# Softmax denominators of the main attention: reciprocal against exp of the negative log with a Newton step

**Trace summary.** How to read it: one execution, slowest core, us unless ns; L and a number is a source line. 1 busy time by engine, 2 the same in 40 slices (tenths; PEclk the granted TensorE clock), 3 DMA queues, 4 the chain that set the end, 5 groups by cost and what they waited for, 6 DMA issues and landing times.

```text
span 116.2 us, 2379 instructions; the slowest of 8 cores (114.7 to 116.2 us)
## 1 busy us (share of the span) xinstructions
PE 94.6 (81%) x753; PEld 68.2 (59%) x753; DVE 90.7 (78%) x197; ACT 67.5 (58%) x192; POOL 54.6 (47%) x55
## 2 busy tenths in 40 slices
PE   0019969889368599899999998697789999999991
PEld 0004324854237488677884954253567779979990
DVE  0477699994998974999987979999996988418922
ACT  4002425854786908636408999755989995293410
POOL 4280747589579403784001174695891030830200
PEclk9999999967999999999999999999999999999999
DMA  2999998256378300000000100030000010000002
GB/s 75 213 252 280 307 328 286 65 139 136 102 179 166 92 1 0 0 6 0 0 0 6 46 8 0 0 90 8 0 0 3 6 24 21 0 6 0 0 0 56
DMA packets 5198, 8.43 MB, mean 73 GB/s; under 512 B 855, under 2 KB 3551, under 8 KB 5087
## 3 DMA queue, kind: packets, MB, share of 16 engines
q1 hardware_dynamic: 5187, 8.29, 26.7%
HBM read 6.37 MB, written 0.85 MB: 62 GB/s over the span
## 4 chain that ended last, share of the span: by engine, by line
PE 50%; DVE 26%; ACT 8%; issue 8%; DMA 3%; POOL 3%; DVEq 0%; ACTq 0%; POOLq 0%
PE ps L1124 42%; DVE ss L968 5%; ACT pw L833 4%; DVE qk L1003 3%; PE ps L1213 3%; DVE rn L981 3%; DMA xtok<-in_x 3%; DVE qkn L990 3%; ACT sq L818 3%; DVE wmx L1023 2%; PE acc L1124 2%; PE ps L1186 2%; DVE pw L608 2%; POOL qk L536 1%; DVE vpe L889 1%
## 5 line engine op out<-in xcount | busy, mean ns | idle before, releaser
L1124 PE MATMUL ps<-Wf,xs 128*128 128x512 f32 x36 | 21.6, 710 | 3.2 <-DVE qkn L990 1.8
L551 POOL TENSOR_TENSOR rs<-qkn,rt 128x512 f32<-128x512 f32 x12 | 16.0, 1343 | 7.6 <-DVE qkn L990 4.7
L536 POOL TENSOR_TENSOR qk<-qk,rs 128x512 f32<-128x512 f32 x12 | 16.3, 1357 | 7.0 <-DVE qk L1003 7.0
L833 ACT ACTIVATE pw<-ps,wmx 128x128 f32<-128x128 f32 x40 | 14.1, 371 | 6.0 <-DVE wmx L1023 6.0
L818 ACT ACTIVATE sq<-ps 128x512 f32<-128x512 f32 x12 | 7.1, 597 | 11.4 <-PE ps L1124 11.3
L1124 PE MATMUL ps<-cb 128*128 128x128 bf16 (+2 forms) x58 | 12.7, 244 | 0.7 <-ACT bdq L812 0.7
L1003 DVE TENSOR_TENSOR qk<-qkn,rt 128x512 f32<-128x512 f32 x12 | 13.0, 1087 | 0.0
L1086 DVE TENSOR_REDUCE mmx<-ps 128x1 f32<-128x512 f32 (+2 forms) x20 | 11.5, 626 | 0.1
L1124 PEld LDWEIGHTS ps<-Wf,xs 128*128 128x128 f32 x36 | 6.8, 220 | 8.2 <-issue 8.1
L1124 PEld LDWEIGHTS ps<-kT,bdq 128*128 128x128 f32 x80 | 10.4, 191 | 2.0 <-issue 1.7
L1124 PE MATMUL ps<-kT,bdq 128*128 128x128 f32 x80 | 10.6, 276 | 1.0 <-ACT kT L752 1.0
(11 more groups left out here) (114 smaller groups left out, 214.7 us busy)
## 6 DMA issues: line engine op xcount, KB each, us to landing
lay<-in_layers SPq DMA_DIRECT2D x2, 789.0 KB, 10.0
ve<-va SPq DMA_DIRECT2D x8, 128.0 KB, 2.3
Wf<-in_wqkv SPq DMA_DIRECT2D x3, 256.0 KB, 5.7
Wf<-in_wqkv SPq DMA_DIRECT2D x1, 768.0 KB, 9.9
stk<-spill SPq DMA_DIRECT2D x6, 128.0 KB, 4.0
stq<-spill SPq DMA_DIRECT2D x6, 96.0 KB, 3.4
rq<-in_rope SPq DMA_DIRECT2D x1, 512.0 KB, 8.4
spill<-part SPq DMA_DIRECT2D x3, 128.0 KB
```

The source lines that it names most:

```text
L536: eng.tensor_tensor(qk[:, b, hs, :], qk[:, b, hs, :], rs[:, b, hs, :], ALU.add).then_inc(s_qk[w], 1)
L551: eng.tensor_tensor(rs[:, b, hs, :].rearrange("p h (a d) -> p h a d", a=2), qkn[:, b, hs, :].rearrange("p h (a d) -> p h a d", a=2)[:, :, ...
L833: act.activation(pw[:, b, w, c, :], src[:, P * c:P * c + P], ACT.Exp, bias=wmx[:, b, k:k + 1], accum_out=wsum[:, b, k:k + 1])\
L1124: return pe.matmul(o, a, b, start=start, stop=stop)
```

**Starting point.**

| what | before |
|---|---|
| time, median of 3 | 121.92 us (117.43 to 122.12) |
| profiled execution, its own time | 117.99 us |
| its span, slowest core | 116.2 us |
| TensorE matmul busy | 94.6 us (81%) |
| VectorE busy | 90.7 us (78%) |
| ScalarE busy | 67.5 us (58%) |
| GpSimd busy | 54.6 us (47%) |
| chain that ended last | TensorE 50%, VectorE 26%, ScalarE 8%, issue 8% |

**Task.**

```python
xn = layernorm(x)                                   # x is (4, 512, 128)
y = x + main_attention(xn) + two_layers(xn)
# main attention, of xn
qkv = (x @ Wqkv).reshape(b, t, 3, H, HD)
scores = einsum('bhqd,bhkd->bhqk', q, k) * scale
scores = scores + head_scales * geo_bias            # a rank-1 term per head
attn = softmax(where(causal, scores, -inf))
out = (attn @ v) @ Wout
# each of the two layers
q, k = rotary_xpos(l2norm(q) * qs, l2norm(k) * ksc)
x = x + local_attention(q, k, v) @ wo               # windows of 64, one back
h = layernorm(shift_token(x)) @ w1 + b1
a, g = split(h)
x = x + (a * gelu(g)) @ w2 + b2
```

**Modification.** In the step mden, ScalarE takes the natural log of the sums out of PSUM into a new tile, mr0, and then the exponential of the negative log, in place. VectorE, in place of one reciprocal, does one Newton step: it writes -s*r into the PSUM bank and then (2 - s*r)*r into mrec. What waits for mrec is as before. ORDER is as before, and the log and the exponential stand at the place of mden in ScalarE's order.

```diff
--- before.py
+++ after.py
@@ -315,6 +315,7 @@
         pm = sb("pm", [P, NPM, 512])
         oraw = sb("oraw", [P, 2, OWN])
         mrec = sb("mrec", [P, OWN])
+        mr0 = sb("mr0", [P, OWN])
         sq = sb("sq", [P, 2, 2 * FH, FD])
         ss = sb("ss", [P, 2, 2 * FH])
         ssc = sb("ssc", [P, 2, 2 * FH])
@@ -392,6 +393,9 @@
         s_mst = sem("main_max_in")
         s_pm = sem("main_exp")
         s_or = sem("main_o_raw")
+        s_mln = sem("main_log")
+        s_mr0 = sem("main_recip_first")
+        s_mrt = sem("main_recip_step")
         s_mrec = sem("main_recip")
         s_on = sem("main_o")
         s_sq = sem("win_squares")
@@ -868,6 +872,15 @@
                     elif g:
                         act.wait_ge(s_mpv, NT * g)
                     act.activation(pm[:, k % NPM, 0:wd], bank(st, 0)[:, 0:wd], ACT.Exp).then_inc(s_pm, 1)
+                elif kind == "mden":
+                    g = st[1]
+                    table(EXP_LOG)
+                    act.wait_ge(*filled(st, 0))
+                    if g:
+                        act.wait_ge(s_mrec, g)
+                    act.activation(mr0[:, :], bank(st, 0)[:, 0:OWN], ACT.Ln).then_inc(s_mln, 1)
+                    act.wait_ge(s_mln, g + 1)
+                    act.activation(mr0[:, :], mr0[:, :], ACT.Exp, scale=-1.0).then_inc(s_mr0, 1)
                 elif kind == "mmaxT":
                     act.wait_ge(*filled(st, 0))
                     act.activation(mmT[:, :], bank(st, 0)[:, 0:P // 2].bitcast(BF16), ACT.Copy).then_inc(s_mmT, 1)
@@ -1100,7 +1113,14 @@
                     dve.wait_ge(*filled(st, 0))
                     if g:
                         dve.wait_ge(s_on, g)
-                    dve.reciprocal(mrec[:, :], bank(st, 0)[:, 0:OWN]).then_inc(s_mrec, 1)
+
+                    sums = bank(st, 0)[:, 0:OWN]
+                    dve.wait_ge(s_mr0, g + 1)
+                    dve.scalar_tensor_tensor(out=sums, in0=sums, scalar=-1.0, in1=mr0[:, :],
+                                             op0=ALU.mult, op1=ALU.mult).then_inc(s_mrt, 1)
+                    dve.wait_ge(s_mrt, g + 1)
+                    dve.scalar_tensor_tensor(out=mrec[:, :], in0=sums, scalar=2.0, in1=mr0[:, :],
+                                             op0=ALU.add, op1=ALU.mult).then_inc(s_mrec, 1)
                 elif kind == "rows":
 
                     dve.wait_ge(s_xr, 16 * NCK)
```

**Outcome.** Change in run time: +0.59%.

| what | before | after |
|---|---|---|
| time, median of 20 | 119.64 us (117.33 to 122.57) | 118.38 us (117.58 to 122.70) |
| ratio to before, 95% interval | | 1.0059 (1.0033 to 1.0084) |
| profiled execution, its own time | 117.99 us | 117.72 us |
| its span, slowest core | 116.2 us | 115.9 us |
| VectorE busy | 90.7 us | 89.8 us |

What follows compares the result with a forecast made beforehand. TensorE was taken to bound the kernel where the change acts; its losses of 0.5 and 0.35 us sum to 0.85 us, giving 122.7 us on the median of 121.92, range 117.8 to 123.6.

Steps and rivals of the forecast that it cites:

- VectorE's relief: Both inversions: a 2.15 us reciprocal gives way to two products of 0.45 us, relieving VectorE of about 1.2 us each time.
- The first wait: First inversion: Ln and Exp run ahead of ScalarE's transposed-weight copies; TensorE's second group of attention products waits about 0.5 us.
- The second wait: Second inversion: the GELU's 1.28 us table load is no longer hidden, the first GELU slips 1.6 us, TensorE loses about 0.35 us.
- The time: Whole kernel: 122.7 us, on the median of 121.92, with a loss of 0.85 us, 0.7%.
- No change by 2%, slightly slower: Whole kernel: 0.7% slower, inside the 2% bound; chances faster 0.07, same 0.76, slower 0.17.
- The granted clock: Strongest way to over 2% slower: TensorE's two waits also lower its granted clock, some 2 us more, 124.9 us.

**Why the prediction was right about the cause and wrong about the time.**

The main cause, outright: the kernel became slower by 0.59% (0.69 us on 117.5) because ScalarE, which takes its work in a fixed order, got a log and an exponential in front of work that TensorE waits for. From the first matmul that spreads the sums of the exponentials to the last addition of output rows the kernel took 19.31 us instead of 18.67; with the change at the first inversion alone it took 18.93, and at the second alone 19.05. With ScalarE's two instructions added to the kernel before, reciprocals kept and the results unread, it took 19.38 us, and its time was 1.0049 of that of the kernel before; with VectorE's products put in for the reciprocals and nothing added to ScalarE it took 18.66 to 18.68 us.

Point by point:

- **VectorE's relief is worth nothing: right.** It was forecast that a reciprocal of 2.15 us goes and two products of about 0.45 us come, with TensorE and not VectorE setting the pace. The products took 0.50 and 0.49 us. With the products alone, and no work added to ScalarE, TensorE's last unbroken stretch of 74 matmuls stayed at 9.23 us.
- **The first wait: right in kind, about twice too large.** The prediction let the log and exponential push ScalarE's two copies of transposed weights back by about 0.5 us, and TensorE's attention products with them. The copies moved by 0.28 us (from 1.30 to 1.58 us behind the matmul of sums) and TensorE lost 0.26. This is the term of the sum that was mis-sized. From the start of the log to the start of the copies the prediction had 1.1 us (95.9 to 97.0), and measured were 0.84 us (95.08 to 95.92): the two took 0.44 and 0.47 us, and the copy starts 0.10 us before the exponential's end (95.55 + 0.47 = 96.02). The 0.49 us that the prediction took for one of them was the mean of 22 exponentials, 16 of 128x320 at 0.45 us and 6 of 128x512 at 0.61. The Trainium skill (ScalarE: Activation LUTs, What ACT_TABLE_LOAD costs) gives an ACTIVATE with immediate scale and bias 186 ns and 0.833 ns for each element of a row, from which I estimate 0.45 us for 320, and says that two in a row overlap by about 93 ns; the trace agrees, with 0.44, 0.47 and 0.10 us.
- **The second wait: right, and its size in part by luck.** The forecast was that the GELU's table load, hidden before, falls behind the exponential, that the first GELU slips by 1.6 us and that TensorE loses 0.35 us at the residual product whose bank the first gated product frees. The GELU slipped by 1.52 us (from 1.55 to 3.07 us behind the matmul) and TensorE lost 0.38 us, waiting for that product. With a square in place of that GELU, which needed no load there, and all else of the change kept, TensorE lost nothing there. But the prediction's own figures, a gated product that ends at 109.15 and a residual product that began at 108.93, make 0.22 us and not 0.35; the larger size comes near the measured one because TensorE began that product's weights at 108.83, a time that the prediction doesn't name.
- **The time: wrong, and this is the step that failed.** The forecast of 122.7 us was 121.92 plus the loss, and 121.92 was the median of only three times, 117.43, 121.92 and 122.12; twenty times of the same kernel have a median of 119.64. The kernel after took 118.38. The range of 117.8 to 123.6 held it, because it carried that spread, but the number in the middle stood on a base that the change had nothing to do with. The loss was forecast as 0.85 us, 0.7%; measured were 0.69 us by the ratio of the times and 0.64 us (0.26 + 0.38) from the first matmul of sums to the last addition, and the first wait's 0.5 us is what made the forecast larger.
- **No change by 2%, slightly slower: it held.** The ratio of 1.0059 has an interval of 1.0033 to 1.0084, so the kernel is slower beyond noise, but far inside 2%.
- **The granted clock: it did not fall.** The way to over 2% slower, that the two waits of TensorE lower its clock, didn't come about: all eight cores of the profiled execution had a mean granted clock of 1.000 after the change (0.984 to 1.000 before).

**What to carry to other kernels.**

Before work is moved to an engine because it has idle time, look at what stands behind it in that engine's order: two times 0.9 us of arithmetic on a ScalarE that was busy for 58% of the span cost 0.64 us, because in both places TensorE needed what stands behind it in the queue. No run here moved that arithmetic to a later place in ScalarE's order, so whether another order wins the 0.64 us back stays open. Look above all at a table load that lies in a gap: an activation of the old set that comes later pushes the load out of the gap, and its 1.28 us then lie in front of the next function: here 0.38 us of TensorE's time. And when times spread by more than the effect, measure from an anchor inside the trace to the end: here that repeated within 0.02 us on eight cores, where the spans of the same cores differed by up to 1.5 us.

**What the runs showed of the hardware that was not expected.**

- A switch of ScalarE's table cost what the load itself took. The exponential ended at 106.41 us, the load ran from 106.42 for 1.28 us, and the GELU began at 107.72: 1.31 us from the one to the other. In the kernel before, a load from 67.15 us, right behind a GELU, was followed by an exponential at 68.45, 1.30 us later. The Trainium skill (ScalarE: Activation LUTs, What ACT_TABLE_LOAD costs) puts a load at about 1283 ns and a drain of about 1380 ns beside it, 2.66 us in all; the load's time agrees, the drain doesn't show in these places, and the measurement decides.
- A late GELU is only partly passed on: the first GELU behind the second inversion slipped by 1.52 us and TensorE lost 0.38, since other matmuls stood in front of the one that waits for its bank. With a square there, and so no load, the first activation was 0.11 us later than before (1.66 against 1.55) and TensorE lost nothing.
